# One of the seven Strassen-Winograd products of each gate and up unit, made for the pair of units together as seven products of quarters

## What was changed

P4 of a gate unit is A22·T4, and so is P4 of its up unit, with the same T4. The two A22 blocks, one above the other, are a 256x1024 matrix; it and T4 are cut in quarters, and the product is made with seven products of four matmuls each, of 128x128 by 128x256. Two of them take the place of the gate unit's P4; the other five stand in the up unit: two behind P1, two behind P5 and one at the end. Pool makes the four sums of T4's quarters once, and in each gate unit the four sums of weight quarters, which go to the blocks that held S2 and S1 of that unit. VectorE and ScalarE combine the quarter products. The up unit has no P4 of its own, and the gate unit's third tile is finished in the up unit. The weights' raw buffers go from three to two, which makes room for the quarters. Down units keep their P4.

```diff
-NR = 3
+NR = 2
...
-    t3x = sb("t3x", [128, T], BF16)
+    with nc.sbuf_tensor("t3x", [128, T], BF16) as t3x:
+        pass
+    xq = sb("xq", [128, 3 * 4 * Q], F16)
...
+    def quart(n):
+        gr, what, j = unit(n)
+        return NP * gr + j - 1 if what < 2 and n >= 0 else None
+    def wq(n, name, k):
+        if name in ("a11", "a12"):
+            return wk(n + 1, A22, k + (4 if name == "a12" else 0))
+        if name == "a22":
+            return wk(n, A22, 4 + k)
+        i = ("s1", "s2", "s3", "s4").index(name)
+        return wk(n, (S2, S1)[i // 2], 4 * (i % 2) + k)
+    def wq_all(n, name):
+        lo = {"a11": 0, "a12": H, "a21": 0, "a22": H}.get(name)
+        if lo is not None:
+            return wblk(n + 1 if name in ("a11", "a12") else n, A22)[:, lo:lo + H]
+        i = ("s1", "s2", "s3", "s4").index(name)
+        return wblk(n, (S2, S1)[i // 2])[:, (i % 2) * H:(i % 2 + 1) * H]
+    QB = {"b11": (0, 0), "t3": (0, Q), "b21": (4, 0), "b22": (4, Q)}
+    QT = {"t1": 0, "t2": 1, "t4": 2}
+    def xqk(name, k):
+        if name in QB:
+            k0, lo = QB[name]
+            o = ((T4 - T1) * NP + k0 + k) * H + lo
+            return xt[:, o:o + Q]
...
+            return xall(T4)[:, k0:k0 + 4, lo:lo + Q]
+        o = QT[name] * 4 * Q
+        return xq[:, o:o + 4 * Q].rearrange("p (k s) -> p k s", s=Q)
+    def tsq(n, i, hh):
+        return ts_sb[n % 2][:, i * H + hh * Q:i * H + (hh + 1) * Q]
+    def sgq(i, hh):
+        return sg_sb[:, i * H + hh * Q:i * H + (hh + 1) * Q]
...
-                ci = res_chunk(u - 6)
+                ci = res_chunk(u - 5)
...
+            g.wait_ge(xt_done, 4)
+            g.tensor_sub(xq_all("t1"), xq_all("t3"), xq_all("b11")).then_inc(xq_done, 1)
+            g.wait_ge(xq_done, 1)
+            g.tensor_sub(xq_all("t3"), xq_all("b22"), xq_all("t3")).then_inc(xq_done, 1)
+            g.tensor_sub(xq_all("t2"), xq_all("b22"), xq_all("t1")).then_inc(xq_done, 1)
+            g.wait_ge(xq_done, 3)
+            g.tensor_sub(xq_all("t4"), xq_all("b21"), xq_all("t2")).then_inc(xq_done, 1)
...
+            def quarter_sums(n, p):
+                g.wait_ge(conv, 2 * (n + 2))
+                g.wait_ge(s_done, 4 * (n + 1))
+                g.wait_ge(p6_mm, n + 1)
+                g.tensor_add(wq_all(n, "s1"), wq_all(n, "a21"), wq_all(n, "a22")).then_inc(wq_done, 1)
+                g.wait_ge(wq_done, 4 * p + 1)
+                g.tensor_sub(wq_all(n, "s2"), wq_all(n, "s1"), wq_all(n, "a11")).then_inc(wq_done, 1)
+                g.wait_ge(p5_mm, n + 1)
+                g.tensor_sub(wq_all(n, "s3"), wq_all(n, "a11"), wq_all(n, "a21")).then_inc(wq_done, 1)
+                g.wait_ge(wq_done, 4 * p + 2)
+                g.tensor_sub(wq_all(n, "s4"), wq_all(n, "a12"), wq_all(n, "s2")).then_inc(wq_done, 1)
...
+                if what == 0:
+                    quarter_sums(n, quart(n))
...
                         t.wait_ge(h_done, 4 * (NP * (gr + 1) - 1) + 2)
                     mm = t.matmul(BA, wk(n, A11, k), mv(B11, k), start=(k == 0), stop=(k == NP - 1))
                 mm.then_inc(p1_mm, 1)
+                pq = quart(n)
+                if what == 1:
+                    E = PB[(n - 1) % 2][3]
+                    t.wait_ge(u2q_done, pq + 1)
+                    for k in range(4):
+                        t.matmul(E[:, 0:Q], wq(n - 1, "a12", k), xqk("b21", k),
+                                 start=False, stop=(k == 3), skip_group_check=True)
+                    for k in range(4):
+                        mm = t.matmul(E[:, Q:H], wq(n - 1, "a22", k), xqk("t4", k),
+                                      start=(k == 0), stop=(k == 3))
+                    mm.then_inc(q24_mm, 1)
                 t.wait_ge(s_done, 4 * n + 3)
                 if n >= 2:
                     t.wait_ge(u2_done, n - 1)
...
+                    t.wait_ge(wq_done, 4 * (pq + 1))
+                    for k in range(4):
+                        t.matmul(BD[:, 0:Q], wq(n - 1, "s3", k), xqk("t3", k),
+                                 start=(k == 0), stop=(k == 3))
+                    for k in range(4):
+                        mm = t.matmul(BD[:, Q:H], wq(n - 1, "s1", k), xqk("t1", k),
+                                      start=(k == 0), stop=(k == 3))
+                    mm.then_inc(q75_mm, 1)
                 t.wait_ge(p1_cp, n + 1)
                 for k in range(NP):
+                    if fresh and k == NP - 1:
+                        t.wait_ge(h_done, 4 * NP * (gr + 1))
                     mm = t.matmul(BA, wk(n, A12, k), mv(B21, k), start=False, stop=(k == NP - 1),
                                   skip_group_check=True)
...
@@ -707,21 +815,38 @@
                         lo, hi = half(hh)
                         t.matmul(PB[(n + 1 + hh) % 2][1], t3w[:, ci * 128:(ci + 1) * 128],
                                  zx[:, lo:hi], start=True, stop=True).then_inc(res_mm, 1)
-                t.wait_ge(u3_done, n + 1)
-                if fresh:
-                    t.wait_ge(t_done, 4 * NP * (gr + 1))
-                elif n == 0:
-                    t.wait_ge(xt_done, 4)
-                for k in range(NP):
-                    mm = t.matmul(BD, wk(n, A22, k), mv(T4, k), start=False, stop=(k == NP - 1),
-                                  skip_group_check=True)
-                mm.then_inc(p4_mm, 1)
+                if what == 0:
+                    t.wait_ge(u3_done, n + 1)
+                    t.wait_ge(wq_done, 4 * pq + 2)
+                    if n == 0:
+                        t.wait_ge(xq_done, 4)
+                    for k in range(4):
+                        t.matmul(BD[:, Q:H], wq(n, "s2", k), xqk("t2", k),
+                                 start=(k == 0), stop=(k == 3))
+                    for k in range(4):
+                        mm = t.matmul(BD[:, 0:Q], wq(n, "a11", k), xqk("b11", k),
+                                      start=(k == 0), stop=(k == 3))
+                    mm.then_inc(q16_mm, 1)
+                if what == 2:
+                    t.wait_ge(u3_done, n + 1)
+                    if fresh:
+                        t.wait_ge(t_done, 4 * NP * (gr + 1))
+                    for k in range(NP):
+                        mm = t.matmul(BD, wk(n, A22, k), mv(T4, k), start=False,
+                                      stop=(k == NP - 1), skip_group_check=True)
+                    mm.then_inc(p4_mm, 1)
                 t.wait_ge(c22_done, n + 1)
                 t.wait_ge(s_done, 4 * n + 4)
                 for k in range(NP):
                     mm = t.matmul(BC, wk(n, S4, k), mv(B22, k), start=False, stop=(k == NP - 1),
                                   skip_group_check=True)
                 mm.then_inc(p3_mm, 1)
+                if what == 1:
+                    t.wait_ge(q5_rd, pq + 1)
+                    for k in range(4):
+                        mm = t.matmul(BD[:, Q:H], wq(n - 1, "s4", k), xqk("b22", k),
+                                      start=False, stop=(k == 3), skip_group_check=True)
+                    mm.then_inc(q3_mm, 1)
         @blk.scalar
         def _(s):
...
                         s.wait_ge(std_up, 4)
+                elif n >= NW and unit(n - NW)[1] == 0:
+                    s.wait_ge(q24_mm, quart(n - NW) + 1)
+                    s.wait_ge(wq_done, 4 * (quart(n - NW) + 1))
                 s.activation(w_sb[(n + 2) % NW][:, b * WB:(b + 2) * WB],
                              raw_sb[(n + 2) % NR][:, b * WB:(b + 2) * WB], AF.Identity,
                              bias=n128[:, :]).then_inc(conv, 1)
@@ -818,6 +946,10 @@
                 if n + 2 < NU - 2:
                     convert(n + 2, 0)
                     convert(n + 2, 2)
+                if what == 1:
+                    s.wait_ge(c21_done, n)
+                    m2 = pair_tiles(gr, j)[1]
+                    s.activation(sg(2), sg(2), AF.Silu, scale=gs_sb[:, m2:m2 + 1]).then_inc(silu_done, 1)
                 if what == 1 or n == NU - 3:
...
-                s.wait_ge(c21_done, n + 1)
-                s.activation(o21, o21, fn, scale=sc2).then_inc(made, 1)
+                if what == 0:
+                    s.wait_ge(q16_mm, quart(n) + 1)
+                    s.copy(tsq(n, C11, 1), PB[n % 2][3][:, 0:Q]).then_inc(q1_cp, 1)
+                else:
+                    s.wait_ge(c21_done, n + 1)
+                    s.activation(o21, o21, fn, scale=sc2).then_inc(made, 1)
...
-            def h_sums(gr, j):
...
+            def h_sums3(gr, j):
                 n0 = NP * gr + j
-                v.wait_ge(h_done, 4 * (n0 + 1))
+                v.wait_ge(h_done, 4 * n0 + 3)
...
+            def h_sum4(gr, j):
+                n0 = NP * gr + j
+                v.wait_ge(h_done, 4 * (n0 + 1))
...
-                o22, o21, o12 = ((sg(3), sg(2), sg(1)) if what == 0 else
-                                 (ts(n, U3), ts(n, P1), ts(n, U2)))
+                o22, o21, o12 = ((sg(3), None, sg(1)) if what == 0 else
```

(64 more changed lines are left out.)

## What the kernel has to compute

```python
def _L0_ffn_ref(hidden_state, gate_w, gate_scale, up_w, up_scale, down_w, down_scale):
    Wg = _dequant(gate_w, gate_scale)      # (w - 128) * scale[:, None], w in 0..255
    Wu = _dequant(up_w, up_scale)
    Wd = _dequant(down_w, down_scale)
    g = jnp.einsum('bsh,ih->bsi', hidden_state, Wg)
    u = jnp.einsum('bsh,ih->bsi', hidden_state, Wu)
    h = jax.nn.silu(g) * u
    return jnp.einsum('bsi,hi->bsh', h, Wd)

x = L0_attn_u                              # (1, 8192, 2048)
x = x + _L0_attn_ref(_layernorm(x, axis=-1), ...)
x = x + _L0_ffn_ref(_layernorm(x, axis=-1), ...)   # I = 8192
```

## Baseline

| | |
|---|---|
| time, median of 3 runs (lowest to highest) | 1263.04 us (1262.79 to 1263.29) |
| time of the profiled execution | 1264.05 us |
| span of its slowest core (all cores) | 1261.5 us (1257.5 to 1261.5) |
| granted TensorE clock of the cores, share of full | 0.990 to 0.998 |
| busy: TensorE matmul, VectorE, ScalarE, Pool | 98%, 64%, 51%, 8% of the span |
| weight loads of TensorE, beside its matmuls | 44% of the span |

### Profiler output for the unedited kernel

The page is one execution under the profiler, slowest core; times in us unless marked ns, Lnnn a source line. Parts: engine busy times, 40 slices in busy tenths (PEclk is TensorE's granted clock), DMA queues, the critical chain, the costliest instruction groups (busy, mean ns, idle before and its releaser), DMA issues.

```text
span 1261.5 us, 17409 instructions; the slowest of 8 cores (1257.5 to 1261.5 us)
## 1 busy us (share of the span) xinstructions
PE 1231.8 (98%) x5710; PEld 553.6 (44%) x5710; DVE 812.5 (64%) x1306; ACT 639.7 (51%) x587; POOL 107.1 (8%) x121
## 2 busy tenths in 40 slices
PE   4899999999999999999999999999999999999998
PEld 1344444444444444444444444444444444444443
DVE  5497777775546777776455776676545677566454
ACT  3366535445564544545566354444655535545561
POOL 7400000001110000000111000000111000000111
PEclk8899999999999999999999999999999999999999
DMA  8922333243776334233677211111767111111665
GB/s 279 326 62 67 83 102 82 69 101 74 144 120 147 84 69 105 78 84 69 132 137 135 63 38 47 51 34 51 122 130 141 42 50 51 35 51 34 130 118 103
DMA packets 33766, 121.14 MB, mean 96 GB/s; under 512 B 3936, under 2 KB 4144, under 8 KB 33680
## 3 DMA queue, kind: packets, MB, share of 16 engines
q0 software_dynamic: 11472, 41.24, 22.3%
q1 hardware_dynamic: 21760, 78.65, 18.8%
q10 hardware_dynamic: 448, 0.15, 0.0%
HBM read 69.97 MB, written 50.33 MB: 95 GB/s over the span
## 4 chain that ended last, share of the span: by engine, by line
PE 96%; DMA 1%; DVE 1%; issue 1%; SPq 0%; ACT 0%; DVEq 0%; ACTq 0%
PE bank L716 13%; PE bank L722 13%; PE bank L680 13%; PE bank L696 13%; PE bank L687 13%; PE bank L692 13%; PE bank L665 13%; PE bank L624 2%; DMA x_sb<-u_in 1%; PE bank L508 1%; PE bank L529 1%; PE bank L708 1%; PE bank L614 1%; PE bank L616 1%; PE bank L523 1%
## 5 line engine op out<-in xcount | busy, mean ns | idle before, releaser
L793 ACT ACTIVATE w<-raw,n 128x2048 f16<-128x2048 uint8 x188 | 366.4, 2000 | 0.0
L817 ACT COPY ts<-bank 128x512 f32<-128x512 f32 x94 | 55.2, 587 | 260.8 <-PE bank L665 259.5
L1136 DVE TENSOR_TENSOR ts<-bank,ts 128x512 f32<-128x512 f32 x93 | 64.3, 692 | 160.9 <-PE bank L680 160.9
L716 PE MATMUL bank<-xt,w 128*128 128x512 f16 x496 | 117.2, 379 | 0.0
L722 PE MATMUL bank<-xh,w 128*128 128x512 f16 x496 | 117.2, 379 | 0.0
L687 PE MATMUL bank<-xh,w 128*128 128x512 f16 x496 | 117.2, 379 | 0.0
L692 PE MATMUL bank<-xt,w 128*128 128x512 f16 x496 | 117.2, 379 | 0.0
L680 PE MATMUL bank<-xt,w 128*128 128x512 f16 x496 | 117.2, 379 | 0.0
L696 PE MATMUL bank<-xh,w 128*128 128x512 f16 x496 | 117.2, 379 | 0.0
L665 PE MATMUL bank<-xh,w 128*128 128x512 f16 x496 | 117.2, 379 | 0.0
L1143 DVE TENSOR_TENSOR ts<-bank,ts 128x512 f32<-128x512 f32 x93 | 64.3, 692 | 40.9 <-PE bank L687 40.9
(11 more groups left out here) (197 smaller groups left out, 1645.5 us busy)
## 6 DMA issues: line engine op xcount, KB each, us to landing
raw<-w_d SPq DMA_DIRECT2D x96, 512.0 KB, 4.0
out_d<-ts POOLq DMA_DIRECT2D x62, 512.0 KB, 7.6
x_sb<-u_in SPq DMA_DIRECT2D x8, 1024.0 KB, 21.2
out_d<-x_sb SPq DMA_DIRECT2D x16, 512.0 KB, 18.7
xs<-u_in SPq DMA_DIRECT2D x16, 512.0 KB, 4.6
out_d<-xs POOLq DMA_DIRECT2D x16, 512.0 KB, 5.5
sg_sb<-out_d SPq DMA_DIRECT2D x2, 512.0 KB, 11.5
out_d<-sg_sb SPq DMA_DIRECT2D x4, 256.0 KB, 3.1
```

The lines of the kernel that those rows point to most:

```text
L716: mm = t.matmul(BD, wk(n, A22, k), mv(T4, k), start=False, stop=(k == NP - 1), skip_group_check=True)
L793: s.activation(w_sb[(n + 2) % NW][:, b * WB:(b + 2) * WB], raw_sb[(n + 2) % NR][:, b * WB:(b + 2) * WB], AF.Identity, bias=n128[:, :]).the ...
L817: s.copy(ts(n, P1), BA).then_inc(p1_cp, 1)
L1136: v.tensor_add(ts(n, U2), BB, ts(n, P1)).then_inc(u2_done, 1)
```

## Measured

The edit cost 3.1% of the run time.

| | before | after |
|---|---|---|
| time, median | 1262.94 us | 1302.24 us |
| lowest to highest, 4 runs each | 1262.79 to 1263.29 | 1301.48 to 1303.06 |
| after / before | | 1.0313, 95% interval 1.0300 to 1.0326 |
| span of the slowest core | 1261.5 us | 1299.9 us |

A forecast was written before the change was run, and what follows sets the result against it. TensorE, busy 98% of the span, was taken to bound the kernel: 1263 - 13.4 gained + 3 at the start + 3 of stalls = 1255.6, forecast as 1255 us because stalls may be hidden, range 1249 to 1266.

The forecast's parts named there:

- TensorE's gain of 13.4 us: In each of 31 pairs, 16 matmuls of 512 columns give way to 28 of 256, saving 0.43 us a pair.
- Pool has time enough: In the gate unit, Pool's first two weight sums take 3.3 us and fit in 5.2 us before P4's place.
- The start: Pool's four sums of T4's quarters, 11.5 us once, may hold up the first gate unit by about 3 us.
- VectorE's chain to the last quarter product: In the up unit from P5's end: 4.1 us against 4.3, hardly any slack; stalls, with down-unit changes, 3 us in all.
- the changes to down units: Four places where stalls were expected, counted with the last quarter product's at 0.1 us a pair, 3 us in all.
- The way to a slower kernel that was named: VectorE's up-unit chain comes 0.7 us late per pair through hand-overs, TensorE loses 22 us: 1271 us; chance of slower 0.18.

## Review

### Why the prediction was wrong

The kernel took 1302.2 us, 39 us more than before, where 1255 us within 1249 to 1266 had been forecast.

**The main cause.** Pool's four sums of weight quarters in each gate unit hold up those operations of VectorE that read two operands from SBUF, and VectorE, pushed back by its own added work, then has such operations left just when Pool begins. In a pair with Pool's sums cut to 8 columns VectorE's sum of P7 is ready 7.25 us behind the gate unit's P1, 1.8 us ahead of the quarter product that needs it, at 9.07. With whole sums on Pool the last product of silu and up (`h_tile`, for B21) takes 0.62 us longer, the hidden-block sum for T4 0.70 and the weight sum S1 0.95, together 2.27, which makes 9.52, and 9.53 us was measured. TensorE lost 46.1 us, in 28 of the 31 pairs, ahead of that product and ahead of P3; the three pairs whose gate unit follows a down unit, where VectorE is not pushed back, lost nothing there. With Pool's sums cut to 8 columns, and all else of the change in place, the kernel took 1255.7 us, with VectorE's added sums cut to 8 columns 1256.4 us, and with Pool's sums alone added to the kernel before 1263.6 us, as long as before. So neither is enough; the two together are. With the same sums made by VectorE instead of Pool, and nothing left out, the kernel took 1258.9 us.

**TensorE's gain of 13.4 us: right.** It stood on 108 ns for a matmul of 256 columns, half of 216, with a weight load of 98 ns under it. Four took 0.43 to 0.44 us in the changed kernel, 108 to 110 ns each. The kernel with Pool's sums cut to 8 columns is 7.5 us faster than before, and its trace still has some 1.5 us lost at the start and 3.5 us at the down units and the last quarter products; of the 13.4 us that leaves 0.9 unaccounted for.

**Pool has time enough: right, and not the question.** Pool's first two weight sums were put at 3.3 us, against 5.2 us from P6's end to P4's place. They ended 422.94 - 420.23 = 2.7 us after the first began, about 2.6 us before TensorE wanted them. This is the step that failed: Pool was asked only whether it finishes in time, and VectorE's durations (0.69 and 0.75 us, and 0.4 us estimated from 0.69) were taken from the rows of a kernel in which Pool did next to nothing beside it. What Pool's sums do to VectorE was not a term of the sum; it is 2.5 us a pair, from the busy time of the weight sums (299.1 us against 257.1), of `h_tile` from SBUF (86.5 against 69.9) and of the T4 sum (32.8 against 13.6).

**The start: a loss came, larger and by another way.** Pool's sums of T4's quarters were to hold up the first gate unit by 3 us. There TensorE waits, but for VectorE, whose sums of hidden blocks ran beside Pool's, as the timeline of the changed kernel shows:

```profile
114.36 2.12 POOL L489 TENSOR_TENSOR xq<-xt,xq 128x1024 f16<-128x1024 f16 x1
114.69 2.08 DVE L1201 TENSOR_TENSOR hb<-hb 128x512 bf16<-128x512 bf16 x1
...
116.63 2.12 POOL L491 TENSOR_TENSOR xq<-xt,xq 128x1024 f16<-128x1024 f16 x1
116.69 2.34 DVE L1202 TENSOR_TENSOR hb<-hb 128x512 bf16<-128x512 bf16 x1
...
122.36 0.59 PE L816 MATMUL bank<-zx,t3w 65*128 65x512 bf16 x2 [1.86 <-DVE ts L1278]
...
124.13 0.60 PE L824 MATMUL bank<-xq,w 128*128 128x256 f16 x4 [1.18 <-DVE ts L1285]
```

A sum of 0.42 us takes 2.08 and 2.34. Pool's own sums of T4's quarters were over at 118.75, and the product that reads them (L824) was due at 120.8. By the starts of the products the waits cost 2.0, 1.3 and 0.6 us, and P3 behind them 1.3 us more, since after these idle stretches it ran at a granted clock of 0.56, near the lower of the two levels (1.2 of 2.4 GHz): 5.2 us. With Pool's weight sums cut to 8 columns and the sums of T4's quarters whole, about 1.5 us of that remained, so most of it came from the weight sums.

**VectorE's chain to the last quarter product: right, and the wrong place to worry.** In the up unit, from P5's end to the last quarter product, it was put at 4.1 us with hardly any slack. It took 3.9 us from its first sum's start, about 4.1 from P5's end, and TensorE lost 1.1 us there in the whole run, and 2.3 us at the changes to down units: 3.4 us, where 3 had been put. The way to a slower kernel that was named, 0.7 us a pair lost there to hand-overs (1271 us), did not happen. The work that runs over goes into the next unit, and that unit's waits were not followed.

The Trainium skill, SBUF — State Buffer, "Who interferes with whom", says that a VectorE instruction with two SBUF inputs contends with a GpSimd (Pool) instruction that reads SBUF, and that a VectorE instruction with at most one SBUF input, outside its two-port modes, does not. The Trainium skill, the same page, "Summary: rules for kernel authors", says that the second of the two to issue blocks fully until the first finishes. The traces agree: 0.68 us became 1.04 to 1.63 for weight sums of two SBUF operands, which ended 0.55 to 0.56 us behind Pool's, and sums with a PSUM operand stayed at 0.68.

### What to carry to other kernels

Before work goes to an idle Pool, look at what VectorE does at that moment: here its operations with two SBUF operands were held up until Pool's were over, so the work was not free even though Pool had time to spare. Here four sums cost VectorE 2.5 us a pair on Pool and 4 x 0.42 = 1.7 us on VectorE itself, and moving them there made the change 0.3% faster than the kernel before instead of 3.1% slower. And follow an engine that is pushed back through the next unit's waits, not only to the wait that the new work is meant for.

### What the runs showed of the hardware

- An operation of VectorE with two SBUF operands that meets a running sum of Pool's does not run at half pace; it ends 0.12 to 0.21 us less than its own undisturbed time after that sum's end. `h_tile` (0.75 us) ended at 421.92 behind 421.38, the T4 sum (0.42) at 423.22 behind 422.94, S1 (0.68) at 425.37 behind 424.82 and S3 (0.68) at 426.94 behind 426.38.
- It goes the other way too: Pool's fourth sum, which met S1, took 1602 ns in the mean, its first and third 1188 and 1160; in the pair shown it ended 1.01 us behind S1 (426.38 against 425.37).
- Matmuls of 128x128 by 128x256 run at 108 to 110 ns with a new weight block for each, half the time of 512 columns.
